# Router and adapter product with the normalised tile stationary and 72 weight columns moving

**Profiler page.** The page is one execution under the profiler, slowest core; times in us unless marked ns, Lnnn a source line. Parts: engine busy times, 40 slices in busy tenths (PEclk is TensorE's granted clock), DMA queues, the critical chain, the costliest instruction groups (busy, mean ns, idle before and its releaser), DMA issues.

```text
span 565.3 us, 12782 instructions
## 1 busy us (share of the span) xinstructions
PE 520.3 (92%) x4556; PEld 363.6 (64%) x4556; DVE 452.4 (80%) x1495; ACT 311.2 (55%) x611; POOL 188.3 (33%) x368
## 2 busy tenths in 40 slices
PE   2778899999999999999999999999999898999995
PEld 0466675666666567667666677754555576878884
DVE  4768789899988988998998888797754778688754
ACT  6711467676666766765767666675764342324140
POOL 2250143422323623232262323226627751423200
PEclk9999699999999999999999999997989978999998
DMA  8728533683772947638285494586684723305022
GB/s 274 270 90 114 76 41 75 136 114 60 95 92 45 120 122 101 84 59 111 57 99 83 57 133 64 77 159 163 228 281 107 200 91 63 123 4 156 13 75 75
DMA packets 47061, 61.96 MB, mean 110 GB/s; under 512 B 8820, under 2 KB 24500, under 8 KB 46998
## 3 DMA queue, kind: packets, MB, share of 16 engines
q1 hardware_dynamic: 43702, 50.91, 49.0%
q0 software_dynamic: 3296, 10.23, 5.1%
HBM read 26.91 MB, written 8.66 MB: 63 GB/s over the span
## 4 chain that ended last, share of the span: by engine, by line
PE 69%; DVE 8%; ACT 4%; issue 4%; DMA 3%; POOL 2%; SPq 2%; ACTq 0%; DVEq 0%
PE bank L486 14%; PE bank L1068 12%; PE bank L465 11%; PE bank L409 9%; PE bank L490 9%; PE bank L425 6%; DVE bank L696 3%; PE bank L476 2%; ACT PR L650 2%; PE bank L1061 2%; DMA raw_wb<-in_WbT 1%; PE bank L1114 1%; DMA KS<-KE 1%; PE bank L448 1%; SPq L916 1%
## 5 line engine op out<-in xcount | busy, mean ns | idle before, releaser
L696 DVE CUSTOM_DVE_ANT_0 bank<-bank,tri 128x512 f32<-128x512 f32 (+3 forms) x512 | 241.3, 512 | 39.0 <-PE bank L409 35.1
L650 ACT ACTIVATE PR<-bank 128x512 f32<-128x512 f32 (+1 forms) x384 | 192.1, 528 | 81.2 <-PE bank L425 77.5
L815 POOL TENSOR_SCALAR_AFFINE_SELECT PR<-PR 128x256 f32<-128x256 f32 x256 | 98.2, 419 | 260.9 <-ACT PR L650 260.9
L409 PE MATMUL bank<-KS,QS 48*128 48x512 f32 (+3 forms) x512 | 142.4, 338 | 8.6 <-DVE MB L696 3.5
L425 PE MATMUL bank<-QS,KS 50*128 50x512 f32 (+3 forms) x512 | 137.4, 352 | 1.8 <-ACT PR L650 1.6
L486 PE MATMUL bank<-HT,WQ 64*128 64x512 f32 (+1 forms) x372 | 108.6, 400 | 2.4 <-DVE HT L1579 2.3
L486 PE MATMUL bank<-HT,WK 64*128 64x512 f32 (+1 forms) x372 | 107.6, 399 | 0.0
L409 PEld LDWEIGHTS bank<-KS,QS 48*128 48x128 f32 x512 | 87.7, 189 | 30.1 <-issue 13.6
L425 PEld LDWEIGHTS bank<-QS,KS 50*128 50x128 f32 x512 | 81.7, 189 | 16.4 <-ACT PR L650 9.6
L465 PE MATMUL bank<-PR,V 128*17 128x512 f32 (+3 forms) x1024 | 83.9, 447 | 0.0
L696 DVE DVE_READ_ACCUMULATOR2_ANT MB<- 128x1 f32 x512 | 71.7, 140 | 0.0
(11 more groups left out here) (137 smaller groups left out, 559.5 us busy)
## 6 DMA issues: line engine op xcount, KB each, us to landing
QS<-QE SPq DMA_DIRECT2D x90, 128.0 KB, 4.5
KS<-KE SPq DMA_DIRECT2D x90, 128.0 KB, 6.5
ao_dram<-AO SPq DMA_DIRECT2D x16, 256.0 KB, 3.5
AON<-ao_dram POOLq DMA_DIRECT2D x4, 1024.0 KB, 6.3
wm_late<-in_wmod POOLq DMA_DIRECT2D x8, 512.0 KB, 7.6
X<-in_x SPq DMA_DIRECT2D x16, 256.0 KB, 4.7
out<-T SPq DMA_DIRECT2D x16, 256.0 KB, 2.0
XH<-in_x SPq DMA_DIRECT2D x3, 1024.0 KB, 7.1
```

The source lines that it names most:

```text
L409: mm = nc.tensor.matmul(MX[ring_bank[entry]][:, off:off + n], QS[rows(h, 48), f, j, qb * 128:(qb + 1) * 128], KS[rows(h, 48), f, j, 0:n], ...
L650: nc.scalar.activation(PR[:, gi, 2 * h + jj, FILL_OFF[s]:FILL_OFF[s] + n], ST[h][:, 0:n], ACT.Exp, scale=HD ** -0.5).then_inc(s_ex[h], 1)
L696: last = nc.vector.tensor_tensor_reduce(out=bank_[:, off:off + n], in0=bank_[:, off:off + n], in1=tri[:, L - n:L], scale=1.0, scalar=NEG, ...
L815: last = nc.gpsimd.affine_select(out=part, in_=part, compare_op=ALU.is_ge, fill=0.0, base=0, pattern=[[0, 2], [1, 128]], channel_multiplie ...
```

**Timings so far.**

| what | value |
|---|---|
| time, median of 3 runs | 564.72 us (564.49 to 566.27) |
| the profiled execution, its own time | 567.0 us |
| its span in the trace | 565.3 us |
| mean granted TensorE clock | 0.967 |
| TensorE busy | 520.3 us (92%), 4556 matmul instructions |
| VectorE busy | 452.4 us (80%) |
| ScalarE busy | 311.2 us (55%) |
| GpSimd busy | 188.3 us (33%) |
| chain that ended last, share by engine | TensorE 69%, VectorE 8%, ScalarE 4% |

**Reference program.**

```python
y = h @ W_base.T + b_base                    # 512 -> 512
z = einsum('bth,erh->bter', h, lora_A[active])          # 4 experts x rank 8
logits = (h @ router_W.T + router_b)[..., active]       # 4 experts
alpha = softmax(log(prior[active] + 1e-12) + logits)
contribs = einsum('bter,eor->bteo', z, lora_B[active]) * 2
out = x + gb * (y + einsum('bteo,bte->bto', contribs, alpha))
```

**Change tried.** The product takes `H2` as the stationary operand, 128 tokens at a time, and moves `ART`, now 36 high and 36 low columns side by side. `ZB` then has tokens on the partitions, and 72 columns for each of four token tiles. The fold matmuls, the `fold` matrix and the ScalarE copy are gone; VectorE copies the high half of all four tiles to `ZC` and adds the low half. TensorE waits for all four `X` tiles of the batch before the product, where it took them one by one. Two pads keep the memory layout.

```diff
--- before.py
+++ after.py
@@ -279,7 +279,8 @@
         raw_wb = sb("raw_wb", [128, KT, D], F32, pbs)
         H2 = [[sb(f"H2_{n}_{i}", [128, KT, L], F32R, pbs) for i in range(2)] for n in range(2)]
         ZST = sb("ZST", [98, L], F32R, pbs)
-        ZTs = sb("ZTs", [128, L], F32, pbs)
+        ZC = sb("ZC", [128, QB, 36], F32, pbs)
+        zc_pad = sb("zc_pad", [128, L - QB * 36], F32, pbs)
         T2 = sb("T2", [128, 2, D], F32, pbs)
         z_pad = sb("z_pad", [128, KT * 128 + 40], F32, pbs)
         BT = sb("BT", [98, D], F32R, pbs)
@@ -295,13 +296,13 @@
         G1 = sb("G1", [128, 2, 128], F32, pbs)
         RPB = sb("RPB", [128, E_ACT, 2], F32, pbs)
         losel = sb("losel", [128, 1], F32, pbs)
-        fold = sb("fold", [128, 40], F32, pbs)
+        fold_pad = sb("fold_pad", [128, 40], F32, pbs)
         xh_pad = sb("xh_pad", [128, 56], F32, pbs)
         with ExitStack() as early:
             raw_wo = sb("raw_wo", [128, KT, D], F32, early)
         GT = sb("GT", [128, 2, 2, D], F32, pbs)
         GBO = sb("GBO", [128, D], F32, pbs)
-        ART = sb("ART", [128, KT, 128], F32R, pbs)
+        ART = sb("ART", [128, KT, 72], F32R, pbs)
 
         bank = [ctx.enter_context(nc.psum_tensor(f"bank{i}", [128, 512], F32)) for i in range(8)]
         MX, ST = [bank[0], bank[1], bank[5]], bank[2:4]
@@ -359,8 +360,7 @@
 
         s_gbo, s_xb, s_f, s_t2, s_y = (sem(n) for n in ("s_gbo", "s_xb", "s_f", "s_t2", "s_y"))
 
-        s_zt, s_ztd, s_zn, s_lg, s_ex2, s_zs, s_zsp, s_zst = (sem(n) for n in (
-            "s_zt", "s_ztd", "s_zn", "s_lg", "s_ex2", "s_zs", "s_zsp", "s_zst"))
+        s_zt, s_lg, s_ex2, s_zs, s_zsp, s_zst = (sem(n) for n in ("s_zt", "s_lg", "s_ex2", "s_zs", "s_zsp", "s_zst"))
 
         s_gate, s_ch, s_pc, s_lset, s_btd = (sem(n) for n in ("s_gate", "s_ch", "s_pc", "s_lset", "s_btd"))
         s_out = [sem("s_out0"), sem("s_out1")]
@@ -1108,11 +1108,13 @@
                 if n == 0:
                     pe.wait_ge(s_lset, 2)
                 pe.wait_ge(s_zst, n)
-                for kt in range(KT):
-                    pe.wait_ge(s_bl, tile_of("X", n, kt) + 1)
-                    for hi in range(2):
-                        mm = nc.tensor.matmul(ZB[:, :], ART[:, kt, :], H2[n % 2][hi][:, kt, :],
-                                              start=(kt == 0 and hi == 0), stop=(kt == KT - 1 and hi == 1))
+                pe.wait_ge(s_bl, tile_of("X", n, KT - 1) + 1)
+                for tt in range(QB):
+                    for kt in range(KT):
+                        for hi in range(2):
+                            mm = nc.tensor.matmul(ZB[:, tt * 72:(tt + 1) * 72],
+                                                  H2[n % 2][hi][:, kt, tt * 128:(tt + 1) * 128], ART[:, kt, :],
+                                                  start=(kt == 0 and hi == 0), stop=(kt == KT - 1 and hi == 1))
                 mm.then_inc(s_zt, 1)
             if kind == "F":
                 i = QB * n + step[2]
@@ -1133,14 +1135,6 @@
                 pe.wait_ge(s_zst, n + 1)
                 nc.tensor.matmul(YF[i][:, :], ZST[:, step[2] * 128:(step[2] + 1) * 128], BT[:, :], start=False,
                                  stop=True).then_inc(s_f, 1)
-            if kind == "ZN":
-                pe.wait_ge(s_ztd, n + 1)
-                pe.wait_ge(s_zs, n)
-                pe.wait_ge(s_z2, 2)
-                for tt in range(QB):
-                    mm = nc.tensor.matmul(ZN[:, tt * 36:(tt + 1) * 36], ZTs[:, tt * 128:(tt + 1) * 128], fold[:, 0:36],
-                                          start=True, stop=True)
-                mm.then_inc(s_zn, 1)
             if kind == "ZS":
                 pe.wait_ge(s_zs, n + 1)
                 for tt in range(QB):
@@ -1172,10 +1166,6 @@
                 if step == ("X", 0, 0):
                     act.wait_ge(s_z2, 3)
                 act_tile(act, kind, n, step[2])
-            if kind == "ZT":
-                act.wait_ge(s_zt, n + 1)
-                act.wait_ge(s_zn, n)
-                nc.scalar.activation(ZTs[:, :], ZB[:, :], ACT.Copy).then_inc(s_ztd, 1)
             if kind == "ZN":
                 act.wait_ge(s_lg, n + 1)
                 nc.scalar.activation(AL[:, 2, :, :], AL[:, 1, :, :], ACT.Exp).then_inc(s_ex2, 1)
@@ -1257,14 +1247,10 @@
                         "p (t w) -> p t w", w=32)[:, :, 0:B], float(c), None, ALU.add).then_inc(s_z2, 1)
             if kind == "A":
                 dve.wait_ge(s_lw, 7 * 16)
-                nc.vector.memset(ART[:, :, :].bitcast(F32), 0.0)
-                link(nc.vector.memset(fold[:, :], 0.0))
-                for r in range(2):
-                    nc.vector.tensor_copy(fold[64 * r:64 * r + 36, 0:36], ident[64 * r:64 * r + 36, 64 * r:64 * r + 36])
                 nc.vector.tensor_scalar(RPB[:, :, 1], RPB[:, :, 1], 1e-12, None, ALU.add)
                 nc.vector.tensor_copy(ART[:, :, 0:36], ARW[:, :, :]).then_inc(s_lset, 1)
                 dve.wait_ge(s_lset, 1)
-                nc.vector.tensor_tensor(ART[:, :, 64:100], ARW[:, :, :], ART[:, :, 0:36].bitcast(F32),
+                nc.vector.tensor_tensor(ART[:, :, 36:72], ARW[:, :, :], ART[:, :, 0:36].bitcast(F32),
                                         ALU.subtract).then_inc(s_lset, 1)
             if kind == "L":
                 dve.wait_ge(s_pv, 2 * NU + 1)
@@ -1304,7 +1290,8 @@
                     ln_normalise(i - 1)
                     ln_normalise(i)
             if kind == "ZN":
-                zn = ZN[:, 0:QB * 36].rearrange("p (t e z) -> p t e z", e=E_ACT, z=EZ)
+                halves = ZB[:, 0:QB * 72].rearrange("p (t h z) -> p t h z", h=2, z=36)
+                zn = ZC[:, :, :].rearrange("p t (e z) -> p t e z", z=EZ)
 
                 def over_tiles(ap):
                     return ap.unsqueeze(1).to_broadcast([128, QB, E_ACT])
@@ -1312,7 +1299,9 @@
                 def over_experts(ap):
                     return ap.unsqueeze(2).to_broadcast([128, QB, E_ACT])
 
-                dve.wait_ge(s_zn, n + 1)
+                dve.wait_ge(s_zt, n + 1)
+                link(nc.vector.tensor_copy(ZC[:, :, :], halves[:, :, 0, :]))
+                link(nc.vector.tensor_tensor(ZC[:, :, :], halves[:, :, 1, :], ZC[:, :, :], ALU.add))
                 link(nc.vector.tensor_tensor(AL[:, 0, :, :], zn[:, :, :, RANK], over_tiles(RPB[:, :, 0]), ALU.add))
                 link(nc.vector.reduce_max(AR1[:, 0, :], AL[:, 0, :, :], AX_X))
                 nc.vector.tensor_tensor(AL[:, 1, :, :], AL[:, 0, :, :], over_experts(AR1[:, 0, :]), ALU.subtract)\
```

**Effect.** Slower: a run takes 1.8% more time than it did.

| | before | changed |
|---|---|---|
| median | 565.5 us (564.49 to 571.38, 4 runs) | 576.6 us (576.50 to 579.07, 4 runs) |
| ratio | | 1.0175, 95% interval 1.0133 to 1.0218 |
| span of the profiled execution | 565.3 us | 574.8 us |
| TensorE busy, matmul instructions | 520.3 us, 4556 | 526.0 us, 4620 |

What follows compares the result with a forecast made beforehand. In the second phase TensorE is busy nearly throughout, VectorE setting the pace behind the product in batches 0 to 2. 2.0 us in each of three batches, 6.0, plus 0.9 in batch 3: 564.7 + 6.9 = 571.6 us, range 568.0 to 575.0.

Steps and rivals of the forecast that it cites:

- A pair costs what a fold instruction costs, 101 ns.: Adapter product on TensorE: 32 pairs of 128x128 load and 72 columns at 101 ns, 3.2 us, 1.43 us more per batch.
- the opposite case of the forecast: Adapter product: loads hide, only columns count, 1.0 us for 32 pairs, product saves 0.8 us; time 562.8 us; faster 0.05.
- VectorE passes the longer product on in batches 0 to 2, and the saved fold does not help there.: Batches 0 to 2, behind the product: the full 1.43 us reaches VectorE; it never waited for the saved 0.81 us fold.
- The copy and the add cost 0.6 us a batch.: VectorE in batches 0 to 2: copying and adding the halves cost about 0.3 us each, making 2.0 us a batch.
- Batch 3 loses 0.9 us.: Start of batch 3: 0.3 us waiting for the last H tile plus 0.6 us of TensorE time, 0.9 us.
- The step that failed: Total over the four batches: +6.9 us on 564.7 us, 571.6 us, with no term for the clock.

**Why the prediction was right in direction and too small.**

The main cause of the slowdown is the number of pairs of a weight load and a short matmul, at a place where VectorE waits. A product of 8 matmuls of 512 columns, 1.81 us, became 32 pairs of a 128x128 load and 72 columns, 3.50 us, ahead of the W product that VectorE needs next. With half of the pairs left out the kernel was 0.5% slower than the kernel before (0.1 to 0.8%) in place of 1.75% (1.33 to 2.18%): by the ratios 64 pairs carried 7.2 of the 9.9 us. From the first adapter product to the end of the trace it took 7.4 us less, at the same loss to a low clock.

- **"A pair costs what a fold instruction costs, 101 ns."** Right in kind, a little small: the chain shows 3.50 us for 32, 109 ns, which is 0.3 us a product more than forecast. That the columns do not set it was measured: with 128 moving columns in place of 72 the product took 3.53 us in place of 3.49 us. So the opposite case of the forecast (only columns count, 1.0 us a product) was far from the chip. The Trainium skill, page TensorE: Matmul & The Clock Gate, section LDWEIGHTS, says that the load's time goes with its columns, at 1.2 a nanosecond; worked out for 128 columns that is an estimate of 107 ns, and the trace's 109 ns a pair is close to it. No run here loads fewer columns in the product, so that the load, and not a fixed cost of each pair, sets the time is likely and not shown.
- **"VectorE passes the longer product on in batches 0 to 2, and the saved fold does not help there."** Right. From the start of the product to the transposes that wait for VectorE, batches 0, 1 and 2 took 2.33, 2.45 and 2.47 us more, where 2.0 was forecast: 1.7 us of it is the product and 0.7 us VectorE's two operations. TensorE's idle waits behind VectorE took up the 0.81 us of the fold: 1.83 us became 3.40 in batch 0, and 0.62 became 2.21 in batch 1. With the product of batches 1 and 2 merely moved behind the third W product, no work changed, all waits of those two batches were gone, and the stretch from the transposes of batch 0 to the product of batch 3 took 70.6 us in place of 74.6 us.
- **"The copy and the add cost 0.6 us a batch."** Right: put alone into the kernel before, they cost 0.65, 0.69 and 0.67 us in batches 0, 1 and 2, and the kernel 0.45% (0.07 to 0.84%).
- **"Batch 3 loses 0.9 us."** About right: the wait for the last H tile was 0.27 us (0.3 forecast), 0.45 us were lost ahead of the product in all, and behind it 1.94 us, of which 1.7 us is clock; without the clock that is 0.7 us.
- **The step that failed: the sum priced all of TensorE's later work at full clock, and so put the cost of a lower clock at nothing.** The profile gives the share of the full clock that TensorE was granted in each stretch. Behind the first adapter product the kernel before had one low stretch, 5.1 us at 0.67, behind the 1.83 us wait, losing 1.7 us. The changed kernel had three: 0.68 over 5.0 us behind the 3.40 us wait, 0.70 over 5.7 us behind the 2.21 us wait, which had been 0.62 us and harmless, and 0.77 over 7.3 us behind the product of batch 3. They lose 5.0 us, 3.3 us more (estimates, from length and share). A second trace of the changed kernel on another chip has the same three. The forecast's 6.9 us stands beside 10.8 - 3.3 = 7.5 us without the clock. The trace of the kernel before had the sign of it, the time of the 12 matmuls right behind its longest wait, where others like them took 3.0 us:

```profile
476.39 4.53 PE L1068 MATMUL bank<-WB,H 128*128 128x512 f32 x12
```

The size of the clock's part is less certain than that it was left out. Ahead of the first product the kernel before had lost 2.3 us to the clock and the changed one 0.7 us, on the same work, so with that piece counted in (9.3 us more in all) the clock accounts for 1.7 us and not 3.3. Over whole executions on a second chip the changed kernel lost 22.1 us in the mean of four runs and the kernel before 19.9 us in six. With some 2 us of clock on top of 7.5 us the forecast would have been about 574 us; that the median came out at 576.6 us, above the upper end of 575.0 us, is in part the scatter of a few runs (the four of the kernel before reach from 564.49 to 571.38 us).

What the low clock comes from is only partly settled. Filling the two waits with useless matmuls removed the low stretches behind them (12 matmuls in 3.0 us in place of 4.1), and did so again in a kernel with 128 moving columns, so a wait is a cause. But with 72 columns the clock then fell behind the products of batches 1 and 2, with TensorE never idle, and nothing was gained: 114.0 us from the first product to the end, filled or not. A low stretch began in or behind 6 of 16 products of 32 pairs with 72 columns, and 1 of 12 with 128 columns; that narrow pairs are the second cause is likely, not shown.

**What to carry to other kernels.**

Swapping which operand stands trades moving columns for weight loads: count the loads. Here 8 loads hidden under 512 columns each became 32 pairs of 109 ns with nothing long to hide them, and folding matmuls worth 0.8 us could not pay for it. Ask next which engine waits behind the product, since a saved instruction in a place where TensorE then idles returns nothing. And when a change lengthens an idle wait of TensorE, here from 0.6 to 2.2 us, look at the granted clock behind existing waits of that length and price the work there at that level; here that was 1.7 us a stretch.

**What the runs showed of the hardware.**

- In fp32r, a pair of a 128x128 load and a matmul took 109 ns with 72 moving columns and 110 ns with 128, and 226 to 231 ns with 512: the load hides under a long matmul, and a short matmul hides under the load or whatever else sets the 109 ns.
- Behind the first adapter product there were 12 idle waits of TensorE between 1.8 and 3.6 us ahead of transposes, for VectorE's tiles, in all traces. 11 had a low-clock stretch behind them; one of 2.48 us, in the kernel before with the two VectorE operations added, had none (its next 12 matmuls took 3.01 us).
- The clock also fell with TensorE at work all the time: behind a product of 72-column pairs, 24 matmuls of 512 columns took 7.31 us and in another batch 8.46 us, in place of 5.7 us.
